# Local attention on one core: the place of the values products in TensorE's order

## The edit

The call of `values` goes from its place behind A's products to the end of the step, behind the dense products of D and C. In step 2, which has none of these, the order is the same as before.

```diff
                         last.then_inc(s["rqt_done"], 1)
-                    if row:
-                        values(row, u)
                     if D and k == 0:
                         n, loaded = D[0], D[3]
                         pe.wait_ge(part_in[PART_2], loaded)
...
                                                             weights[:, W_1 + m * P:W_1 + (m + 1) * P], xg[:, :],
                                                             start=True, stop=True)
                                 last.then_inc(s["h_done"], 1)
+                    if row:
+                        values(row, u)
             rows(pe, lambda layer: None, iteration)
```

## The computation

```python
# attention: 16 heads of 64, windows of 32 that also see the window before
q, k, v = split(x @ Wqkv)
q, k = rotary(l2norm(q) * qs), rotary(l2norm(k) * ksc)
sim = einsum('bhwie,bhwje->bhwij', bq, look(bk)) * 8
sim = where(mask, -max, sim)
out = einsum('bhwij,bhwje->bhwie', softmax(sim), look(bv))   # the values products
x = x + out @ Wo
# feed-forward
a, gate = split((layernorm(x) * g + b) @ W1 + b1)
x = x + a * gelu(gate) @ W2 + b2
```

## The kernel as it stood

| | us |
|---|---|
| time, median of three (lowest to highest) | 5797.53 (5788.45 to 5801.63) |
| the profiled execution's own time | 5784.99 |
| its span | 5783.2 |
| TensorE (PE) busy | 5490.1 (95%) |
| ScalarE (ACT) busy | 3995.5 (69%) |
| VectorE (DVE) busy | 3631.9 (63%) |
| GpSimd (POOL) busy | 2653.2 (46%) |

### Its profile

The page is one execution under the profiler, slowest core; times in us unless marked ns, Lnnn a source line. Parts: engine busy times, 40 slices in busy tenths (PEclk is TensorE's granted clock), DMA queues, the critical chain, the costliest instruction groups (busy, mean ns, idle before and its releaser), DMA issues.

```text
span 5783.2 us, 146589 instructions
## 1 busy us (share of the span) xinstructions
PE 5490.1 (95%) x51848; PEld 3278.6 (57%) x51848; DVE 3631.9 (63%) x8009; ACT 3995.5 (69%) x10790; POOL 2653.2 (46%) x2284
## 2 busy tenths in 40 slices
PE   5999999999999789999999999999999999999997
PEld 2444444444444356666666666666666666666665
DVE  3666776677667456666666666666666666656664
ACT  2555555555555478787887778787888788878885
POOL 2211221112211166656665666666666666665663
PEclk9999999999999899999999999999999999999999
DMA  3232222222332133333333333333333333333332
GB/s 85 61 71 74 57 73 67 74 64 66 74 75 63 54 103 97 100 104 108 97 100 99 108 100 101 94 109 103 102 93 108 104 104 93 97 115 103 93 98 89
DMA packets 144825, 517.35 MB, mean 89 GB/s; under 512 B 29884, under 2 KB 46140, under 8 KB 125676
## 3 DMA queue, kind: packets, MB, share of 16 engines
q1 hardware_dynamic: 142572, 507.58, 31.0%
q10 hardware_dynamic: 1536, 0.40, 0.0%
HBM read 224.98 MB, written 30.68 MB: 44 GB/s over the span
## 4 chain that ended last, share of the span: by engine, by line
PE 44%; ACT 12%; issue 6%; DVE 2%; POOL 1%; DMA 0%; SPq 0%; ACTq 0%; DVEq 0%; POOLq 0%
PE b_qk L1442 9%; PE b_c L1483 6%; PE b_pt L1381 5%; PE b_o L1401 5%; ACT probs L1144 5%; PE b_sc L1369 4%; PE b_nv L1417 3%; PE b_qk L1453 3%; PE b_sc L1360 2%; ACT L1183 2%; ACT L79 2%; PE b_c L1513 2%; PE b_nv L1513 1%; ACT ln_n L1109 1%; PE b_c L1488 1%
## 5 line engine op out<-in xcount | busy, mean ns | idle before, releaser
L436 ACT ACTIVATE eT<-b_e 128x512 f32<-128x512 f32 (+1 forms) x1664 | 903.2, 594 | 871.5 <-PE b_e L754 751.2
L1144 ACT ACTIVATE probs<-b_sc,nb,rq 128x96 f32<-128x96 f32 (+1 forms) x3072 | 1322.5, 449 | 8.7 <-DVE nb L1277 7.5
L509 DVE CUSTOM_DVE_ANT_0 junk<-b_s,mq 128x1024 bf16<-128x1024 f32 (+1 forms) x1024 | 998.9, 990 | 373.3 <-PE b_s L736 359.1
L1068 POOL TENSOR_TENSOR probs<-probs,rsums 128x512 f32<-128x512 f32 (+1 forms) x768 | 717.2, 934 | 666.4 <-DVE rsums L1213 665.9
L1268 DVE TENSOR_REDUCE b_sc<-b_sc 128x4 f32<-128x512 f32 (+1 forms) x768 | 486.1, 633 | 837.6 <-PE b_sc L1369 837.5
L1131 ACT ACTIVATE probsT<-b_pt 128x512 f32<-128x512 f32 x768 | 455.9, 594 | 579.7 <-PE b_pt L1381 579.7
L1442 PE MATMUL b_qk<-xs,weights 128*128 128x256 f32 x3072 | 740.3, 384 | 59.5 <-ACT sq L1158 31.8
L750 PE MATMUL b_e<-mk,identb 128*128 128x512 bf16 (+1 forms) x1664 | 636.7, 383 | 20.6 <-ACT eT L436 19.9
L1144 ACT ACTIVATION_READ_ACCUMULATOR probs<-b_sc,nb,rq 128x1 f32 x3072 | 645.9, 210 | 0.0
L754 PE MATMUL b_e<-q_op,k_op 75*128 75x256 bf16 (+1 forms) x3328 | 639.8, 273 | 0.0
L1442 PEld LDWEIGHTS b_qk<-xs,weights 128*128 128x128 f32 x3072 | 556.4, 191 | 144.9 <-issue 74.5
(11 more groups left out here) (133 smaller groups left out, 8348.8 us busy)
## 6 DMA issues: line engine op xcount, KB each, us to landing
rot_p<-rot_s SPq DMA_DIRECT2D x768, 256.0 KB, 2.4
rkb<-rk_scr SPq DMA_DIRECT2D x192, 512.0 KB, 6.4
k_op<-k_scr SPq DMA_DIRECT2D x192, 300.2 KB
v<-v SPq DMA_DIRECT2D x192, 256.0 KB, 3.6
k_scr<-kp SPq DMA_DIRECT2D x48, 400.2 KB, 3.5
weights<-in_ffn_w SPq DMA_DIRECT2D x27, 512.0 KB, 5.0
ctxT<-in_ctx SPq DMA_DIRECT2D x17, 800.5 KB, 8.7
q_op<-q_scr SPq DMA_DIRECT2D x144, 64.0 KB
```

Of the source, the lines that this page charges most:

```text
L436: nc.scalar.activation(eT[0:n, g % 2, i * 512:(i + 1) * 512], b_e[i][0:n, :], ACT.Exp).then_inc(s["e_ready"], 1)
L509: nc.vector.tensor_tensor_reduce(junk[:, half, 0:n], b_s[u % 2][:, 0:n], mq[:, p, qt, half * 1024:half * 1024 + n], 1.0, LOWEST, ALU.add, ...
L1068: nc.gpsimd.tensor_tensor(pu, pu, rsums[:, u % 2, :].unsqueeze(2).to_broadcast([P, 4, w]), ALU.mult).then_inc(s["pn_ready"], 1)
L1144: last = nc.scalar.activation(probs[:, t, k % 2, 2 * e + h, c0:P], b_sc[:, 512 * e + h * w:512 * e + (h + 1) * w], ACT.Exp, bias=nb[:, k % ...
```

## A guess before measuring

TensorE's program order was taken to bound the six layers. Losses of 0.6 (step 4), 0.3 (step 6) and 0.1 (step 7) less a 0.57 gain made about +0.4 us, in 96 iterations some 40: 5835 us, 8 in 10 between 5788 and 5866.

## Timing with the edit

Change in run time: +0.91%.

| | before | after |
|---|---|---|
| time, median (lowest to highest), us | 5797.6 (5788.45 to 5801.63) | 5849.39 (5837.87 to 5853.36) |
| executions | 4 | 4 |
| span of the profiled execution, us | 5783.2 | 5836.1 |
| TensorE busy, us | 5490.1 | 5427.4 |

The ratio is 1.0091, with a 95% interval from 1.0074 to 1.0108: some 52 us more. The clock granted to TensorE is the same in both profiles (0.993), and so is the number of instructions.

A forecast was written before the change was run, and what follows sets the result against it.

The forecast's parts named there:

- The way to the other side: Inputs of steps 4 to 7 come earlier, new waits stay hidden: 55 us less, 5743 us; faster by over 0.2%: 0.15.

## Looking back

### Why the prediction was right in its direction, and where its terms were off

The prediction said 5835 us; 5849.39 us were measured, 52 us more than before where it had forecast about 40. A loop iteration has eight steps (`k` from 0 to 7); the times below are those of a regular iteration, from the first masks of a step to the first masks of the next.

The main cause of the loss is that the values products (the small matmuls of the probabilities with v) no longer fill the time in which TensorE waits for its next dense input. Moved behind the dense product in step 4 alone, they made the kernel 52 us slower (5842.85 against 5790.7 us), with a new wait of 0.53 us an iteration for GpSimd's copy of `x1`, the sum that the centering product of step 4 reads. With the whole change and that copy made earlier, by moving VectorE's sum `x1` ahead of the step's maximum, the kernel took 5793.41 us; the same sum moved in the kernel before changed nothing that can be measured (5786.22 against 5790.7 us).

Step 4 was forecast to lose 0.6 us to this copy and lost 0.59 (4.21 to 4.80 us). The prediction let the copy hang on the step's scores; the run with the sum moved shows that only VectorE's program order held it there, not its data. Step 6 was forecast to lose 0.3 us in waiting for xg, the input of the first feed-forward products, and lost 0.25.

Steps 1 and 3 were forecast to gain 0.19 us each, since a dense product right behind another has its weights loaded early; they gained 0.19 and 0.20. In the trace the first load starts 0.21 us ahead of the output projection in step 1, where behind the values products both started at once. The move in these two steps alone made the kernel faster, 5748.64 against 5790.7 us. The Trainium skill's page "TensorEngine Tiling (Array Packing)", section Key Properties, says that a change of the tiling mode drains TensorE; the trace agrees as far as one can see it, in 1.92 us for eight projections behind the 128x64 values products against 1.73 us behind full-size products, but it does not tell a drain from a late weight load.

That the switch from values products to masks costs about what the switch from dense products to masks did was forecast too, and held: with the values products moved ahead of the masks in steps 1 and 3 the masks and scores that follow step 3 took 0.28 and 0.50 us as before, and the kernel got faster.

The step that failed is the gain of step 5, put at 0.19 us because nothing had to be waited for. With the move in step 5 alone the kernel took 5791.55 us against 5788.49 us, and in its trace the step stays at 3.75 us: the masks of step 6 wait 0.24 us for ScalarE's exponentials. The trace of before listed no wait there, since TensorE reached these masks just as ScalarE got ready; "nothing to wait for" was true of the dense product that now came earlier and not of the end of the step. In the whole change step 5 gained 0.02 us.

A second term was too small: the loss of step 7 was put at 0.3 us (TensorE waits there for gt, VectorE's copy out of the bank that its next product overwrites), of which the wait of 0.65 us for ScalarE at the masks of step 1 should leave 0.1. Step 7 did lose 0.29 us, but step 0 got only 0.10 shorter (5.82 to 5.72), so 0.19 remained. What the prediction left out is that the values products filled a wait in step 0 too: the W2 product needs hT, the gated hidden values, and starts 3.64 us after the step's first masks with the change and 3.63 without it. The values products, now behind W2, used up most of ScalarE's slack of 0.65 us themselves. With the move in steps 0, 6 and 7 alone (5831.53 against 5788.49 us) the wait for ScalarE was gone and one of 0.59 us for hT had come.

Together these two terms are 0.17 + 0.09 = 0.26 us an iteration. The forecast terms summed to 0.43 us; with these 0.26 more, and 0.07 less for steps 3, 4 and 6, which came out a little better than forecast, that is the 0.62 us measured in a regular iteration. In 96 of them that would be 59.5 us, and the span of the profiled execution grew by 52.9: some 7 us came back in the other iterations, for which the prediction had no term. That this brought the measured time nearer to the forecast is luck.

The way to the other side, that the shorter steps 1, 3 and 5 pull the other engines forward and hide the new waits, did not happen: GpSimd's copy, xg and gt end 3.53, 2.44 and 2.24 us after the first masks of their own step with the change as without it (within 0.01 us), so they move together with TensorE's steps and a shorter step before gains nothing on them.

### What to carry to other kernels

Work with no near deadline is worth most directly in front of a product whose input comes late: before moving it, look at what each later instruction in its place would have to wait for, step by step and not for the loop as a whole. The same move gained 42 us in two steps, did nothing in one, lost 52 us in another and 43 us in the three that remained. A saving on an engine that reaches its next instruction just as another engine releases it is worth nothing, though the trace lists no wait there; compare the ends of both.

### What was not expected of the hardware

TensorE's busy time moved the other way from the kernel's time: 63 us less busy, 53 us longer. Part of the busy time of before was dense products that started together with their own weight load: the eight of the output projection show as 1.99 us behind the values products and as 1.89 us behind other dense products. The page "Perfetto Trace Analysis" of the Trainium skill, section Identifying the Most-Contended Engine, warns that matmul occupancy says little of how close a kernel is to its bound. Here the trace agrees: with the move in steps 1 and 3 alone TensorE was busy for 95% of a span of 5743.4 us, and in the kernel before also for 95%, of 5783.2 us.
